# A fused tokeniser, two attentions and an expert layer: first norm by pairs of tiles, late expert loads in pieces, last sums on VectorE and TensorE

### Which function is being tuned?

```python
h = patches @ W + b + pos_emb
h = h + attention(layernorm(h))
x = layernorm(h)
x = x + attention2(layernorm(x) * w1n + b1n)          # qkv, softmax, projection
xn2 = layernorm(x) * w2n + b2n
gates = softmax over the two highest of (xn2 @ w_gate)
for e in range(8):
    moe += gates[:, e] * (gelu(xn2 @ W1[e] + b1[e]) @ W2[e] + b2[e])
out = h + x + moe
```

### What was edited?

Four edits. The first norm, turn and lift of group 0 go by pairs of tiles, in a new order of the first stages (from `low.2` on, FRONT is as it was), and `out_hi` is rounded later on ScalarE. There are 12 empty matmuls ahead of the loop instead of 20. The loads of experts 6 and 7 are both issued by ScalarE, in two and four pieces. GpSimd's adds of `final` are gone: VectorE adds pairs 0 to 2 behind the loop, and TensorE adds pair 3 into its bank.

```diff
-IDLE_SLOTS = 20
+IDLE_SLOTS = 12
 FRONT = """
-    tok.0.0 add.0.0 tok.0.1 rows.0 tok.1.0 add.0.1 ln.0.0 turn.0.0 low.0 add.1.0 tok.1.1 lift.0.0 add.1.1
-    qk.0.0.0 v.0.0.0 qk.0.0.1 qk.0.0.2 ln.0.1 qk.0.0.3 turn.0.1 qk.0.0.4 v.0.0.1 low.2 score.0.0 lift.0.1
+    tok.0.0 add.0.0 tok.0.1 ln.0.0.0 turn.0.0.0 add.0.1 lift.0.0.0 ln.0.0.1 low.0 tok.1.0 turn.0.0.1 add.1.0
+    lift.0.0.1 qk.0.0.0 qk.0.0.1 rows.0 tok.1.1 qk.0.0.2 add.1.1 qk.0.0.3 ln.0.1 qk.0.0.4 v.0.0.0 turn.0.1
+    v.0.0.1 low.2 score.0.0 lift.0.1 ...
+PIECES = {6: 2, 7: 4}
...
# SyncE
             load_slots(0)
             load_slots(1)
-            sp.wait_ge(exp_lo, LOW_PARTS * (EXPERTS - 3))
-            load_expert(EXPERTS - 2)
# GpSimd
-            for p in range(TILES // PAIR // 2, TILES // PAIR):
-                pool.wait_ge(ld_y[p], 32)
...
-                    nc.gpsimd.tensor_tensor(R[:, s, :], R[:, s, :], final[:, k, s, :], ALU.add).then_inc(pool_added, 1)
# ScalarE
-            act.wait_ge(ld_out, 16)
-            nc.scalar.activation(out_hi[:, :, :, :], raw_out[:, :, :, :], ACT.Copy).then_inc(small_hi, 1)
...
+            def load_late(e):
+                act.wait_ge(exp_lo, LOW_PARTS * (e - 1))
+                for c in range(0, RAW, RAW // PIECES[e]):
+                    s = slice(c, c + RAW // PIECES[e])
+                    act.dma_start(raw_e[:, e % 2, s], w_exp[e][:, s]).then_inc(ld_e[e % 2], 16)
...
+                    if stage == ("qk", 0, 0, 0):
+                        act.wait_ge(ld_out, 16)
+                        nc.scalar.activation(out_hi[:, :, :, :], raw_out[:, :, :, :], ACT.Copy).then_inc(small_hi, 1)
...
+            act.wait_ge(ld_xg[0], 16)
+            load_late(EXPERTS - 2)
             act.wait_ge(kept, 1)
             lift_slots(0)
-            act.wait_ge(exp_lo, LOW_PARTS * (EXPERTS - 2))
-            act.dma_start(raw_e[:, (EXPERTS - 1) % 2, :], w_exp[EXPERTS - 1]).then_inc(ld_e[(EXPERTS - 1) % 2], 16)
             lift_slots(1)
+            load_late(EXPERTS - 1)
# VectorE
-                if k == SLOT_TILES - 1:
-                    add_answers(0)
                 if SENT + 3 <= k < SLOT_TILES + 1:
                     place_answer(k - 1)
-                    add_answers(1)
...
+            for p in range(TILES // PAIR - 1):
+                add_answers(p)
             for p in range(TILES // PAIR):
-                if p == TILES // PAIR // 2:
-                    dve.wait_ge(pool_added, TILES // PAIR)
                 dve.wait_ge(given, DIRECT - 1 + p + 1)
# TensorE
-                        pe.wait_ge(xt_ready, XT[2 * n, g] + 1)
+                        pe.wait_ge(xt_ready, TURNED[2 * n, g] + 1)
...
+            def add_answers(p):
+                pe.wait_ge(ld_y[p], 32)
+                for k in range(2):
+                    for i in range(PAIR):
+                        nc.tensor.matmul(psum[:, SUM_BANKS[p], i * PADN:i * PADN + D], ident, final[:, k, PAIR * p + i, :],
+                                         start=False, stop=False, skip_group_check=True)
...
                 for p in range(TILES // PAIR):
+                    if i == DIRECT - 1 and p == TILES // PAIR - 1:
+                        add_answers(p)
```

More of the change, by code:

```diff
@@ new lines @@
+    tok.0.0 add.0.0 tok.0.1 ln.0.0.0 turn.0.0.0 add.0.1 lift.0.0.0 ln.0.0.1 low.0 tok.1.0 turn.0.0.1 add.1.0
+    lift.0.0.1 qk.0.0.0 qk.0.0.1 rows.0 tok.1.1 qk.0.0.2 add.1.1 qk.0.0.3 ln.0.1 qk.0.0.4 v.0.0.0 turn.0.1
+    v.0.0.1 low.2 score.0.0 lift.0.1 soft.0.0 soft.0.1 flip.0.0 qk.0.1.0 high.1 score.0.1 soft.0.2 mix.0.0
+    soft.0.3 mix.0.1 flip.0.1 qk.0.1.1 qk.0.1.2 norm.0.0 mix.0.2 mix.0.3 qk.0.1.3 qk.0.1.4 norm.0.1 turn.1.0
+    low.1 lift.1.0 score.0.2 soft.0.4 soft.0.5 proj.0.0.0 flip.0.2 v.0.1.0 proj.0.0.1 v.0.1.1 mix.0.4 mix.0.5
@@ new lines @@
+    high.2 ln.2.0 turn.2.0 score.0.3 lift.2.0 qk.1.0.0 soft.0.6 lowd.2.0 qk.1.0.1 norm.0.2 soft.0.7 flip.0.3
+    qk.1.0.2 qk.1.0.3 qk.1.0.4 mix.0.6 mix.0.7 score.1.0 high.3 post.2.0 lowd.2.1 lowd.2.2 norm.0.3 soft.1.0
+    soft.1.1 turn.1.1 score.1.1 lift.1.1 soft.1.2 soft.1.3 proj.0.1.0 flip.1.0 proj.0.1.1 v.1.0.0 ln.2.1 v.1.0.1
+    flip.1.1 mix.1.0 mix.1.1 norm.1.0 turn.2.1 mix.1.2 lift.2.1 post.2.1 mix.1.3 lowd.3.0 qk.1.1.0 norm.1.1
+    lowd.3.1 turn.3.0 lift.3.0 qk.1.1.1 qk.1.1.2 lowd.3.2 proj.1.0.0 high.4 proj.1.0.1 qk.1.1.3 ln.4.0 qk.1.1.4
@@ new lines @@
+    v.1.1.0 turn.4.0 lowd.4.0 score.1.2 lift.4.0 soft.1.4 v.1.1.1 score.1.3 soft.1.5 lowd.4.1 flip.1.2 high.5
+    mix.1.4 mix.1.5 lowd.4.2 lowd.5.0 soft.1.6 lowd.5.1 soft.1.7 norm.1.2 flip.1.3 lowd.5.2 gate.0 mix.1.6
+    turn.3.1.0 lift.3.1.0 route.0 mix.1.7 scat.0 norm.1.3 rest.2 rest.3 proj.1.1.0 turn.3.1.1 lift.3.1.1 ln.4.1.0
+    proj.1.1.1 turn.4.1.0 scat.1 lift.4.1.0 high.6 ln.4.1.1 rest.0 rest.1 gate.1 turn.4.1.1 scat.2 lift.4.1.1
+    route.1 scat.3 gate.2 keep.0 route.2 lowd.6.0 lowd.6.1 lowd.6.2 bias.0 keep.1 high.7 bias.1 owner.0 scat.4
@@ L80 @@
+    lowd.7.0 lowd.7.1 scat.5 hold.0 lowd.7.2 scat.6 scat.7
 """
@@ L121 @@
 XT = {stage[1:]: u for u, stage in enumerate(s for s in ORDER if s[0] == "turn")}
+TURNED = {key[0:2]: u for key, u in XT.items()}
 AFFINE = {stage: u for u, stage in enumerate(s for s in XT if s[0] in (2, 4))}
@@ L335, in vit_moe_kernel @@
         ld_y = [sem(f"ld_y{p}") for p in range(TILES // PAIR)]
-        summed, stored, pool_added = sem("summed"), sem("stored"), sem("pool_added")
+        summed, stored = sem("summed"), sem("stored")
         def ring_bank(key):
@@ L553, in _ @@
                     send_answers(k - 2)
-            added = 0
-            for p in range(TILES // PAIR // 2, TILES // PAIR):
-                pool.wait_ge(ld_y[p], 32)
[L558 to L561, removed]
-                    nc.gpsimd.tensor_tensor(R[:, s, :], R[:, s, :], final[:, k, s, :], ALU.add).then_inc(pool_added, 1)
-                    added += 1
         def split_expert_hi(act, e, *layers):
-            act.wait_ge(ld_e[e % 2], 16 * (e // 2 + 1))
+            act.wait_ge(ld_e[e % 2], 16 * (e // 2 + PIECES.get(e, 1)))
             if e == 0:
@@ L1151, in _ @@
                     take_turn(stage)
-                    if j == 0 and g == 0:
+                    if j == 0 and g == 0 and first == 0:
                         pe.wait_ge(ld_const, LD_CONST)
```

### What did one profiled run look like?

How to read it: one execution, slowest core, us unless ns; L and a number is a source line. 1 busy time by engine, 2 the same in 40 slices (tenths; PEclk the granted TensorE clock), 3 DMA queues, 4 the chain that set the end, 5 groups by cost and what they waited for, 6 DMA issues and landing times.

```text
span 300.0 us, 9727 instructions
## 1 busy us (share of the span) xinstructions
PE 256.2 (85%) x3878; PEld 233.0 (78%) x3878; DVE 218.5 (73%) x493; ACT 134.2 (45%) x311; POOL 108.9 (36%) x212
## 2 busy tenths in 40 slices
PE   1999949988799499959787888998999999999754
PEld 1997847977688387859666667998999999998744
DVE  0478653769557967987778966999887667668793
ACT  1233441444822445521061526994665675564300
POOL 4011000020002001000566622667888778887260
PEclk9999995999969779967998599999999999999995
DMA  7998400000005004000932784111211121100603
GB/s 255 409 398 310 185 4 4 2 4 2 5 4 186 2 2 186 5 2 4 357 124 95 242 294 185 44 44 45 65 56 57 50 66 60 52 32 16 204 20 105
DMA packets 15035, 31.37 MB, mean 105 GB/s; under 512 B 2056, under 2 KB 11856, under 8 KB 13968
## 3 DMA queue, kind: packets, MB, share of 16 engines
q1 hardware_dynamic: 12256, 23.81, 22.8%
q0 software_dynamic: 1728, 4.20, 4.0%
q10 hardware_dynamic: 1008, 2.76, 2.3%
HBM read 22.95 MB, written 7.81 MB: 103 GB/s over the span
## 4 chain that ended last, share of the span: by engine, by line
PE 52%; DVE 22%; issue 8%; POOL 8%; DMA 6%; ACT 2%; SPq 0%; POOLq 0%; DVEq 0%; ACTq 0%
PE psum L1338 8%; PE psum L1367 6%; PE psum L1241 6%; PE psum L1177 5%; PE psum L1122 5%; PE psum L1351 3%; PE psum L1145 3%; PE psum L1369 3%; PE psum L1218 2%; PE psum L1130 2%; PE psum L1302 2%; DMA xg<-xs 2%; DMA tokw<-in_tok_w 2%; POOL h_hi L520 2%; POOL rstd L466 2%
## 5 line engine op out<-in xcount | busy, mean ns | idle before, releaser
L466 POOL TENSOR_TENSOR rstd<-var_eps,minus_half 128x4 f32<-128x4 f32 (+2 forms) x7 | 7.8, 1111 | 110.1 <-DVE var_eps L746 66.0
L1367 PE MATMUL psum<-wr,h_hi 128*128 (+1 forms) x138 | 42.8, 371 | 4.2 <-DVE y_out L1007 2.3
L1338 PE MATMUL psum<-wr,xg_hi 128*128 (+1 forms) x138 | 39.6, 341 | 0.3 <-DVE xg_lo L996 0.3
L1369 PE MATMUL psum<-wr,h_lo 128*128 (+1 forms) x138 | 34.6, 251 | 0.0
L1338 PE MATMUL psum<-wr,xg_lo 128*128 (+1 forms) x92 | 30.9, 336 | 0.0
L1241 PE MATMUL psum<-V,St 32*32 32x17 f32 x1536 | 19.1, 191 | 13.8 <-issue 13.1
L1047 DVE TENSOR_TENSOR h_lo<-h,h_hi 128x384 fp32r<-128x384 f32 x46 | 26.6, 613 | 5.5 <-POOL h_hi L520 5.2
L1367 PEld LDWEIGHTS psum<-wr,h_hi 128*128 128x128 f32 x138 | 26.0, 188 | 5.6 <-issue 5.5
L542 POOL DMA_INDIRECT xs<-X,slots x16 | 16.9, 1055 | 32.5 <-DVE X L942 28.5
L1241 PEld LDWEIGHTS psum<-V,St 32*32 32x32 f32 x1536 | 17.2, 121 | 14.0 <-issue 12.9
L529 POOL DMA_INDIRECT ys<-y_out,slot_row x20 | 24.3, 1216 | 9.3 <-DVE y_out L1007 4.3
(11 more groups left out here) (192 smaller groups left out, 655.6 us busy)
## 6 DMA issues: line engine op xcount, KB each, us to landing
raw_e<-in_w_exp SPq DMA_DIRECT2D x7, 1344.0 KB, 6.2
xg<-xs SPq DMA_DIRECT2D x23, 136.0 KB, 2.1
patches<-in_xT SPq DMA_DIRECT2D x3, 768.0 KB, 10.3
raw_small<-in_wqkv SPq DMA_DIRECT2D x2, 896.0 KB, 8.4
ys<-blank SPq DMA_DIRECT2D x1, 1536.0 KB, 12.7
final<-ys SPq DMA_DIRECT2D x8, 192.0 KB, 3.8
raw_e<-in_w_exp ACTq DMA_DIRECT2D x1, 1344.0 KB, 6.8
xs<-blank SPq DMA_DIRECT2D x6, 136.0 KB, 3.0
```

What stands on the lines that cost most here:

```text
L1338: ins = nc.tensor.matmul(o, x[:, b, s], w_cols(e, part * HID + half * HALFH, HALFH), start=(j == 0), stop=(j == 4))
L1367: nc.tensor.matmul(acc[:, 0:2 * D], h_hi[:, b, s], w_cols(e, at, 2 * D), start=(c == 0), stop=False, skip_group_check=True)
L1369: ins = nc.tensor.matmul(acc[:, 0:D], h_lo[:, b, s], w_cols(e, at, D), start=False, stop=(c == HC - 1), skip_group_check=True)
```

### How fast was the old version?

| | us |
|---|---|
| median of 3 runs (lowest, highest) | 303.01 (301.65, 303.8) |
| the profiled execution's own time | 302.14 |
| its span in the profile | 300.0 |
| mean granted TensorE clock, share of full | 0.914 |
| TensorE matmuls busy | 256.2 (85%) |
| VectorE busy | 218.5 (73%) |
| ScalarE busy | 134.2 (45%) |
| GpSimd busy | 108.9 (36%) |

### Did it help?

Slower: a run takes 1.4% more time than it did.

The changed kernel takes 308.21 us (median; 305.75 to 308.52) against 303.4 us before (301.65 to 304.69). The ratio is 1.0137, with a 95% interval of 1.0086 to 1.0187: it is slower, by about 1.4%. A ratio compares, for each kernel, only the executions within 1.5% of its fastest, while a median takes all of them, so the two can differ. The profiled execution took 307.99 us, with a span of 306.2 us (before 302.14 and 300.0).

The account below looks back on a forecast made before the run. The prediction took a chain of waits through first stages, entry to the expert loop and tail to bound the kernel: 303.0 + 4.5 - 2.5 - 3.6 = 301.4 us, range 297.5 to 304.8.

Parts of the forecast that it names:

- the new order loses in the first stages: First stages: first query matmul at about 25.0 us, TensorE idle some 4 us before it, first softmax 4 to 5 us later.
- that hole and projection cost 4.5 us: First stages: last 4.07 us of projection behind two query matmuls delay the first softmax; 4.5 us charged, attention having no slack.
- the way to the other side: Early stages: shorter filling and the 4 us hole drop TensorE's clock, slowing queries and first expert tiles; 305 us.
- eight empty matmuls fewer, with expert loads out of the slot rows' way, gain 2.5 us: Entry to the expert loop: fewer empty matmuls and a mostly removed wait for slot rows together gain 2.5 us.
- The part of the filling: Entry to the loop: eight of twenty empty matmuls go, 2.5 us, but ScalarE and VectorE waits leave about 1.2 us gained.
- the second part: Entry to the loop: expert loads leave SyncE's queue, so the 1.48 us wait for slot rows mostly goes; 1.3 us.
- the last sums gain 3.6 us: Tail: last answer leaves TensorE's queue about 5 us earlier, VectorE adds behind it give back 1.5; gain 3.6 us.
- slower by over 1%: Whole kernel: the outcome of a changed kernel more than 1% slower than before, chance 0.12.

Follow-up runs that it names:

- second profile: The changed kernel run once more, unaltered, beside the run with ten unread matmuls: 306.53 us, ratio 1.0085 (1.0041 to 1.0128) to the kernel before.

### Why was the prediction wrong?

**The main cause.** The change is 1.37% slower because it moves the last part of the patch projection, 4.07 us of TensorE work that used to run while VectorE made weights and lifts, behind the first query matmuls, which wait for VectorE. TensorE stands empty for 3.52 us, its granted clock falls to 0.50, and the projection then takes 5.6 to 5.9 us on the path to the first softmax, which starts 6.2 to 7.0 us later. With that one part moved back, and the norm still by pairs, the kernel took 300.84 us; with the new first stages alone, on the kernel before, 309.68 us, a ratio of 1.0271.

**That the new order loses in the first stages.** Held. I put the first query matmul at 25.0 us, and it starts at 24.65; the hole was seen, at 4 us for a measured 3.52. The cost of the order, with the clock kept up by ten unread matmuls, was 4.5 us at the first softmax, the figure in the sum.

**The term that was mis-sized: that hole and projection cost 4.5 us.** They cost 6.2 to 7.0 us at the first softmax. The missing 1.7 to 2.5 us are the lower clock behind the hole. I named that drop, but as the way to the other side and not in the sum. Two rows could have moved it in: TensorE was granted 1.00 from 5 to 35 us, where it was busy 28.4 of 30 us, and only 0.80 from 35 to 60, where it had gaps. The Trainium skill, "TensorE: Matmul & The Clock Gate", section "What's actually happening", says that "the default state is throttled, and activity releases the throttle". The trace agrees: the granted clock was 0.50 directly behind the hole, and 1.00 when the hole was filled.

**That eight empty matmuls fewer, with expert loads out of the slot rows' way, gain 2.5 us.** Mis-sized as well: from the last token scatter to the fourth answer it is 1.2 us in the changed kernel's trace and 0.8 to 1.0 in four others, all against the one trace of before. (With the new first stages alone, the same entry as before took about 1 us longer than in that trace, so the base itself is uncertain by that much.) The part of the filling, forecast at 1.2 us, came out near that: from the scatter to the first product of the loop it is 8.3 us before and 7.2 in all six traces with twelve empty matmuls. The twelve took 5.33 us in the first profile, near half clock throughout; the eight that were cut had run at full clock. What failed is the second part, 1.3 us for the slot rows: TensorE had waited 1.48 us for them, and in the changed kernel it waits 1.73 and 0.46 us for the rows of later tiles. With the old first stages and the new loads it waits 1.32 and 1.10 us. In three other traces part of that wait is gone, but the products there ran at half clock. Why the rows still come late was not tested; the DMA engines were busy with a share of 1.03 just before.

**That the last sums gain 3.6 us.** Held in size in four traces, though not in the changed kernel's first profile. From the 20th answer to the end the old last sums took 24.75 and 24.5 us in two traces; the new ones took 20.9 to 21.0 us in four, which is 3.5 to 3.8 less. In the changed kernel's first profile they took 23.05 us: TensorE's granted clock was 0.52 from 290 to 292 us, with matmuls of 0.57 us instead of 0.36, and 1.00 in the same stretch of its second profile. The mechanism is as forecast. The last answer comes 5.2 us earlier (11.6 us behind the 20th instead of 16.8), since it no longer stands behind adds, and what follows it gives back 1.5. The last matmuls that put answers in place ran at a granted clock of 0.50 before and of 1.00 after. VectorE's comparison of 128x1024 takes 1.22 us and not 2.02. The Trainium skill, "SBUF — State Buffer", section "Who interferes with whom", says that a VectorE instruction with two SBUF inputs contends with a GpSimd instruction that reads SBUF. The comparison and the adds have two such inputs, and so far the trace agrees: beside GpSimd's adds the comparison took 2.02 us and an add 0.97, without them 1.21 and 0.57, in the same trace. A 128x192 cast with one input had also gone from 0.26 to 1.12 us beside them.

**The sum.** I forecast +4.5 - 2.5 - 3.6 = -1.6 us. The halves measured +8.2 us (5.3 to 11.1) by the ratio for the first stages alone, and -3.0 us (-1.5 to -4.6) for the rest alone: 299.22 us with the old first stages, where my terms say -6.1. The chance for slower by over 1%, which is what happened, was put at 0.12. By stretch of the span, in us against the one trace of before:

| stretch | forecast | changed kernel, first profile | second profile |
|---|---|---|---|
| start to first softmax | +4.5 | +7.0 | +6.2 |
| first softmax to last token scatter | 0 | +2.1 | +3.0 |
| last token scatter to fourth answer | -2.5 | -1.2 | -1.0 |
| fourth to 20th answer | 0 | 0.0 | +0.2 |
| 20th answer to the end | -3.6 | -1.7 | -3.7 |
| sum | -1.6 | +6.2 | +4.7 |

So the first stages missed by 2.5 and 1.7 us. The second stretch, which the forecast put at nothing, missed by 2.1 and 3.0, about as much.

**What stays open.** From the first softmax to the start of VectorE's sums that stand ahead of the expert loop, code that no edit touches, the trace of before has 138.1 us and that of the new first stages alone 137.0, but five others 140.2 to 141.1 (and 142.3 with ten unread matmuls in the hole). It eats 2 to 3 us of the gain. In the kernel with the old first stages 1.6 of its 2.8 us have come by 116 us, with the same instructions and a lower grant; where the rest comes from was not followed. Windows of the kernel before, then of that kernel:

```profile
105.00:110.00 5.00, 5.00 (x104) 4.27 (x97) 2.25 (x5) 1.15 (x2) 0.00 (x0) 0.65 0.02 3
110.00:115.00 5.00, 5.00 (x32) 4.32 (x32) 4.08 (x8) 4.38 (x6) 0.00 (x0) 1.00 0.21 51
```

```profile
105.00:110.00 5.00, 5.00 (x124) 4.37 (x124) 2.47 (x5) 0.69 (x1) 0.00 (x0) 0.50 0.01 3
110.00:115.00 5.00, 5.00 (x26) 4.32 (x25) 2.65 (x3) 3.10 (x5) 0.00 (x0) 0.83 0.00 0
```

The clock rises later there. Why it should do so with the other edits in the program, or whether that is chance in eight traces, was not tested. Nor was it shown that the clock's 1.7 to 2.5 us reach the end of the kernel: with ten unread matmuls in the hole the first softmax came 1.7 us earlier, and the whole kernel took 1.0047 of the time before (0.9984 to 1.0111), where the changed kernel beside it took 1.0085 (1.0041 to 1.0128). The intervals overlap, so it may or may not.

### What carries over to other kernels?

Before a stage is pulled forward on one engine, write down what every engine does in the meantime: a reordering that starts the consumer 0.7 us earlier lost 4.5 us at full clock, because independent work of the same engine had filled that wait. Where an order opens a hole on TensorE, price the work behind it by its rows at the lower clock. And time the parts of a mixed change apart: here a gain of 1.0% in the entry and tail was hidden under a loss of 2.7% in the first stages.

### What did the runs show of the hardware?

The granted clock fell to 0.50 behind a hole of only 3.5 us, at the same place in three traces, and stayed there for the next 2.5 us although TensorE was busy throughout. Twelve empty matmuls of 512 columns took 5.33 us where twenty had taken 6.29: in those two traces the clock rose in the middle of the twenty and not within the twelve, so the eight that were cut had been the cheap ones. In the other traces twelve took 4.7 to 5.4 us and twenty 7.00. The same kernel can meet the clock in another phase from one execution to the next: near 290 us the changed kernel was granted 0.52 in one profile and 1.00 in the other, and behind the twelve empty matmuls, from about 187 to 190 us, 1.00 in the first and 0.50 in the second. VectorE operations beside GpSimd's adds took about 0.8 us more each: a comparison of 128x1024 2.02 us instead of 1.21, a subtraction of 128x192 1.15 us instead of 0.36.
